# Routing and result gathers of a four-stage kernel: the step table computed first, one-pass one-hots, gathers by pick, resident down weights

## The chip, the cores and the metric

The kernel runs on one core of a Trainium2 chip. The metric is the device time of one execution in microseconds (us). The kernel before took 1208.69 us (median of 3 runs, 1207.71 to 1210.51).

## The reference

Four layers follow each other on 1024 tokens of 256 features, each with a residual and a layer norm: retention, a 4-bit feed-forward layer, attention with 32 heads, and a mixture of experts. The change is in the last one (and puts one transfer into the second). Biases and the clamps at 7.0 left out, the last layer is

```
logits = x @ gate_w.T + gate_b                       # 32 experts
topk_logits, topk_idx = jax.lax.top_k(logits, 4)
topk_weight = softmax(topk_logits)
xt = repeat(x, 4)[order]                             # rows sorted by expert
gate, up = ragged_dot(xt, w_gate, sizes), ragged_dot(xt, w_up, sizes)
activated = (up + 1.0) * gate * sigmoid(1.702 * gate)
outs = ragged_dot(activated, w_down, sizes)[inv]     # back to the tokens
y = sum(outs * topk_weight, axis=1); x = layernorm(x + y)
```

The inputs are fixed. Routed by this reference, the 4096 rows fill 50 windows of 128 rows (an expert with 526 rows fills five, one with 8 rows one).

## The kernel before, in words

The engines' programs are written out by hand, one function for each engine in each stage, and wait for each other on semaphores. `moe_stage` is the last stage. The names: `xa` is the normed attention output (256 features of 8 tiles of 128 tokens), `x_rows` its copy in memory, `xg` (which is `x_tok`) the gathered rows, `xsT` their transposes, `w` a ring of expert weights, `y_rows` the results in memory.

**Routing.** DVE takes the four best logits of each token (`sel`), PE counts them by expert (L1701) and ranks them (L1703, L1707). DVE turns ranks into places (`place`, `key`, `kept`, `pos`), splits a place into `high` (which tile of 128 sorted rows) and `low` (which row in it), and writes one-hots of both: `is_row` for each token tile and pick, `is_tile` for all at once, and `id_tile`, which is `is_tile` times the token's number. PE multiplies `is_row` by `id_tile`, 32 matmuls of 32 columns in float32 (L1715), which gives `ids`, the tokens in sorted order. POOL gathers `x_rows` by `ids`, one indirect DMA for each of 32 tiles (L1446).

**Step table.** After the one-hots DVE works out `where`: for each of 63 windows (32 tiles and 31 possible breaks) its first row and its expert. Windows behind the last occupied one point to a tile of zeros.

**Windows.** For window k PE transposes the gathered tile k+1 while there are any (L1731, up to k = 30), does gate and up (4 matmuls, L1747, the row offset from a register that PE loads from `where`), and the down product of window k-2 (L1758). DVE adds biases and multiplies (L1627, L1631, L1658), ACT does the activation (L1485) and copies the result to one of eight buffers `yb` (L1491). In the windows 8 to 15 DVE also works out, with seven small instructions each (L1604 to L1620), the place of each token's results (`wrow`) and their weights (`coef`).

**SP's queue.** SP issues 28 loads of an expert's three matrices (384 KB, L1414), then in iteration k one load for window k+28 and the store of result k-2 (128 KB, L1427). Each load has its expert read from `where` into a register ahead of it. ACT can copy result k only when the store of result k-8 has landed.

**End.** When all 63 stores have landed, POOL gathers the results, 32 indirect DMAs (8 token tiles by 4 picks, L1456) into a ring of 16. DVE adds a base (`b_down` by `coefT`, L1777, L1785, L1663) to `xa`, adds the gathered rows (L1672), and the final norm follows.

The ring of 16, `yb` and the activations lie in the memory of `is_row`, so the profile calls them all `m_is_row`. In the feed-forward stage and till the attention stage SP issues nothing.

Of the kernel before, what the change touches and what calls it, by code (L numbers as in the profile page):

```python
# [458 lines left out]
def ffn_stage(nc, ps, x_tok, xT_h, xT_l, ident, ffn, spent, d):  # L459

    with ExitStack() as ctx:
# [15 lines left out]
        block = ctx.enter_context(nc.Block())  # L477

# [827 lines left out]
def moe_stage(nc, ps, x_tok, ident, norm_in, spent, d, out):  # L1306

    with ExitStack() as ctx:
# [4 lines left out]
        y_rows = nc.dram_tensor("y_rows", (WINDOWS * P, D), F32).ap()  # L1313
        NX, NY, NG, NW = NT, 8, 16, 28
# [19 lines left out]
        is_row = sb("is_row", [P, NT, TOPK, P])  # L1334
        is_tile, id_tile = sb("is_tile", [P, NT, TOPK, TILES]), sb("id_tile", [P, NT, TOPK, TILES])
# [3 lines left out]
        where = sb("where", [P, 2], I32)  # L1339
# [6 lines left out]
        w = sb("w", [P, NW, 3 * D])  # L1346
        xsT = sb("xsT", [P, KD, ROWS + P])
        xT = xsT[:, :, 0:S]
        yg = is_row[:].rearrange("p t k n -> p (t k n)").rearrange("p (n c) -> p n c", c=D)
        yb = yg[:, 0:NY, :]  # L1350
        gate, glu, up, act_0, act_1 = (yg[:, NY + n, :].rearrange("p (j q) -> p j q", j=2) for n in range(5))
# [10 lines left out]
        is_row_done, id_chain, ids_mm, ids_done = (sem(n) for n in (  # L1362
            "is_row_done", "id_chain", "ids_mm", "ids_done"))
# [5 lines left out]
        w_loaded = [sem(f"w_loaded{j}") for j in range(NW)]  # L1369
# [5 lines left out]
        y_stored, yg_loaded = [sem(f"y_stored{j}") for j in range(NY)], [sem(f"yg_loaded{j}") for j in range(NG)]  # L1375
# [4 lines left out]
        chosen = sel[:].bitcast(F32)  # L1380

# [19 lines left out]
        def _(sp):  # L1401
# [9 lines left out]

            def load_weights(k):
                e = sp.value_load(where[k:k + 1, 1:2], min_val=0, max_val=NE - 1)
                sp.dma_start(w[:, k % NW, :], d["m_w"][bass.ds(e, 1)].rearrange("o p c -> (o p) c"))\  # L1414
                  .then_inc(w_loaded[k % NW], 16)

            sp.wait_ge(where_done, 2)
            for k in range(NW):
                load_weights(k)
            for k in range(WINDOWS + 2):  # L1420
                if k + NW < WINDOWS:
                    sp.wait_ge(down_mm, k + 1)
                    load_weights(k + NW)
                if k >= 2:
                    n = k - 2
                    sp.wait_ge(y_done, n + 1)
                    sp.dma_start(y_rows[n * P:(n + 1) * P, :], yb[:, n % NY, :]).then_inc(y_stored[n % NY], 16)  # L1427
            for t in range(NT):
# [5 lines left out]
        def _(pool):  # L1434
# [13 lines left out]
            pool.wait_ge(wrow_done, 1)  # L1448
            for j in range(NY):
                pool.wait_ge(y_stored[j], 16 * len(range(j, WINDOWS, NY)))  # L1450
            for t in range(NT):
                for k in range(TOPK):
                    n = t * TOPK + k
                    if n >= NG:
                        pool.wait_ge(sum_done, n - NG + 1)
                    pool.indirect_dma_start(yg[:, n % NG, :], None, y_rows,  # L1456
                                            bass.IndirectOffsetOnAxis(wrow[:, t, k:k + 1], 0))\
                        .then_inc(yg_loaded[n % NG], 16)
# [3 lines left out]
        def _(act):  # L1462
# [11 lines left out]
            act.activation(mineT[:], ps[0:NE, 4, 0:P], ACT.Copy).then_inc(mineT_done, 1)  # L1474

# [11 lines left out]
            def results(k):  # L1487
# [6 lines left out]
            for k in range(WINDOWS + 2):  # L1494
# [4 lines left out]
                if k >= 2:  # L1499
                    results(k - 2)  # L1500
            for th in range(NHALF):
                act.wait_ge(coefT_mm, th + 1)
                act.activation(coefT[:, th * HALF:(th + 1) * HALF], ps[0:NE, 6 + th, :], ACT.Copy)\
                   .then_inc(coefT_done, 1)

        @block.vector
        def _(dve):
# [22 lines left out]
            dve.tensor_tensor(sel[:], marked[:, :, 0:NE], logit[:, :, 0:NE], ALU.not_equal).then_inc(sel_done, 1)  # L1530
# [351 lines left out]
```

## Time and profile before

| | |
|---|---|
| median of 3 runs | 1208.69 us |
| the profiled execution | 1206.42 us, span 1204.6 us |
| PE busy | 1059.7 us (88%) |
| DVE busy | 796.5 us (66%) |
| last stage | from 994.0 us of the span to its end |
| routing up to the first gather | 1005.0 to 1032.4 us |
| 63 windows on PE | 1037.7 to 1150.0 us |
| gathers of the results and the final norm | 1150.4 to 1204.6 us |

The span is that of the traced instructions; the execution's own time is 1.8 us longer. A span or a duration says how long an engine was at work on a row; a wait is named with the engine or the transfer whose end came last before it. PEclk is the clock granted to PE, 1.00 being 2.4 GHz and 0.50 being 1.2 GHz.

### The profile page before, as it was taken

Reading aid. Unit: us, or ns where it says so; the run is one execution under the profiler, and the core shown is the slowest. Engines: PE = TensorE matmul, PEld = TensorE weight load, DVE = VectorE, ACT = ScalarE, POOL = GpSimd, SP = SyncE. Lnnn points to the kernel's source line nnn. Section 1 sums busy time; section 2 is a strip of 40 time slices with the busy share of each in tenths; the row PEclk is TensorE's granted clock in tenths of the full one; section 3 lists DMA queues with packets and bytes.
Section 4 is the critical chain, followed back from the end, with each engine's and each line's share of the span. In section 5 each row is a group of like instructions: output and inputs, shape, how many; then the busy total and the mean of one; then the engine's idle time right before and its main releaser. Section 6 shows DMA issues by size and latency. Waiting matters only on the chain. (4 is left out here: it accounts for less than half of the span.)

```text
span 1204.6 us, 22982 instructions
## 1 busy us (share of the span) xinstructions
PE 1059.7 (88%) x6411; PEld 922.8 (77%) x6411; DVE 796.5 (66%) x1874; ACT 597.4 (50%) x1763; POOL 570.3 (47%) x636
## 2 busy tenths in 40 slices
PE   6888967999999999999999999999999975769930
PEld 4765956888888887888888788888888865759920
DVE  3767656777767776767677667777777746266644
ACT  3003225666666665665667566666667631225410
POOL 0520025655566574657556556746655530531055
PEclk9776978999999999999999999999999995689965
DMA  9500010121001102110111210111101111999533
GB/s 280 134 1 1 1 53 10 26 64 26 20 19 54 27 19 74 20 24 22 54 22 25 65 28 19 54 27 20 27 19 27 22 24 46 327 387 324 174 100 105
DMA packets 55194, 83.45 MB, mean 69 GB/s; under 512 B 15088, under 2 KB 33520, under 8 KB 54032
## 3 DMA queue, kind: packets, MB, share of 16 engines
q1 hardware_dynamic: 50832, 72.40, 20.7%
q0 software_dynamic: 3072, 8.39, 2.2%
q8 instruction: 58, 0.95, 0.3%
q10 hardware_dynamic: 1152, 1.05, 0.3%
q14 instruction: 80, 0.66, 0.2%
HBM read 71.34 MB, written 10.49 MB: 68 GB/s over the span
## 5 line engine op out<-in xcount | busy, mean ns | idle before, releaser
L940 ACT ACTIVATE a_probs<-ps,a_nbias 128x128 f32<-128x128 f32 (+7 forms) x256 | 193.0, 754 | 154.8 <-DVE a_nbias L1054 153.5
L1054 DVE CUSTOM_DVE_ANT_0 ps<-ps,a_mask,a_nqrs 128x128 f32<-128x128 f32 (+7 forms) x256 | 206.9, 823 | 61.5 <-issue 37.1
L1066 DVE TENSOR_TENSOR a_pT_l<-ps,a_pT_h 128x512 fp32r<-128x512 f32 x288 | 185.2, 685 | 92.8 <-ACT a_pT_h L950 92.7
L812 POOL TENSOR_TENSOR a_qsum<-a_qrot 128x512 f32<-128x512 f32 x64 | 82.1, 1283 | 229.4 <-DVE a_qrot L704 229.4
L950 ACT ACTIVATE a_pT_h<-ps 128x512 fp32r<-128x512 f32 x288 | 160.1, 621 | 11.2 <-PE ps L1211 10.3
L1211 PE MATMUL ps<-ident,a_probs 128*128 128x128 f32 x1152 | 154.9, 274 | 4.8 <-DVE a_pT_l L1066 3.7
L1211 PEld LDWEIGHTS ps<-ident,a_probs 128*128 128x128 f32 x1152 | 130.2, 140 | 18.0 <-DVE a_pT_l L1066 8.0
L55 PE MATMUL ps<-a_kT_h,a_qT_h 128*128 128x512 f32 (+3 forms) x384 | 132.3, 345 | 12.1 <-DVE a_qT_l L1041 3.5
L56 PE MATMUL ps<-a_kT_l,a_qT_h 128*128 128x512 f32 (+3 forms) x384 | 133.3, 347 | 0.0
L57 PE MATMUL ps<-a_kT_h,a_qT_l 128*128 128x512 f32 (+3 forms) x384 | 133.1, 347 | 0.0
L55 PE MATMUL ps<-a_pT_h,a_v_h 128*128 128x512 f32 x288 | 126.1, 438 | 0.0
L57 PE MATMUL ps<-a_pT_h,a_v_l 128*128 128x512 f32 x288 | 113.8, 395 | 0.0
L56 PE MATMUL ps<-a_pT_l,a_v_h 128*128 128x512 f32 x288 | 113.7, 395 | 0.0
L826 POOL TENSOR_TENSOR a_oT<-a_oT,a_recip 128x512 f32<-128x512 f32 x64 | 99.7, 1558 | 16.9 <-ACT a_oT L987 11.7
L55 PEld LDWEIGHTS ps<-a_kT_h,a_qT_h 128*128 128x128 f32 x384 | 72.4, 189 | 32.6 <-issue 10.7
L837 POOL TENSOR_TENSOR a_oT_l<-a_oT,a_oT_h 128x512 fp32r<-128x512 f32 x64 | 85.0, 1329 | 9.6 <-POOL a_oT_h L833 7.6
L55 PE MATMUL ps<-a_wset_h,a_oT_h 128*128 128x256 f32 x256 | 77.8, 304 | 6.2 <-POOL a_oT_l L837 4.6
L56 PEld LDWEIGHTS ps<-a_kT_l,a_qT_h 128*128 128x128 f32 x384 | 72.5, 189 | 12.8
L987 ACT ACTIVATE a_oT<-ps 128x512 f32<-128x512 f32 x64 | 38.4, 601 | 86.4 <-PE ps L57 85.8
L1747 PE MATMUL ps<-m_xsT,m_w 128*128 x504 | 70.6, 286 | 10.7 <-issue 10.7
L57 PEld LDWEIGHTS ps<-a_kT_h,a_qT_l 128*128 128x128 f32 x384 | 72.6, 189 | 8.3
L918 ACT ACTIVATE a_square<-ps 128x128 f32<-128x128 f32 x256 | 67.2, 280 | 21.7 <-DVE a_qrot L704 20.8
(254 smaller groups left out, 2467.8 us busy)
## 6 DMA issues: line engine op xcount, KB each, us to landing
m_w<-in_m_w SPq DMA_DIRECT2D x63, 384.0 KB, 5.5
a_recip<-recip_rows SPq DMA_DIRECT2D x64, 256.0 KB, 3.7
a_wset<-in_a_wset SPq DMA_DIRECT2D x8, 1024.0 KB, 6.0
y_rows<-m_is_row SPq DMA_DIRECT2D x63, 128.0 KB, 4.0
r_xT<-in_xT SPq DMA_DIRECT2D x1, 1024.0 KB
x_tok<-in_x SPq DMA_DIRECT2D x1, 1024.0 KB
f_quant<-in_f_up_q SPq DMA_DIRECT2D x1, 1024.0 KB
f_scale<-in_f_up_scale SPq DMA_DIRECT2D x2, 512.0 KB
```

The lines of the kernel that those rows point to most:

```text
L55: pe.matmul(out, w_h, x_h, start=start, stop=False)
L56: pe.matmul(out, w_h, x_l, start=False, stop=False)
L57: return pe.matmul(out, w_l, x_h, start=False, stop=stop)
L812: pool.tensor_tensor(qsum[:], qrot[:, 0, :], qrot[:, 1, :], ALU.add).then_inc(q_sum, 1)
L826: pool.tensor_tensor(oT[:].rearrange("p (h q) -> p h q", h=SET), oT[:].rearrange("p (h q) -> p h q", h=SET), recip[:].rearrange("p (q h) - ...
L837: pool.tensor_tensor(oT_l[:, s % 2, :], oT[:], oT_h[:, s % 2, :].bitcast(F32), ALU.subtract)\
L940: act.activation(probs[:, s % 2, h, 0:L], score_bank(s, h), ACT.Exp, scale=-1.0, bias=nbias[:, s % 2, h:h + 1], accum_out=total[:, s % 2, ...
L950: act.activation(pT_h[:, u % FBUF, :], turn_bank(("p", s, kt)), ACT.Copy).then_inc(pT_hi, 1)
L1054: dve.tensor_tensor_reduce(out=score_bank(s, hh), in0=score_bank(s, hh), in1=mask[:, S - L:S], scale=nqrs[:, s % 2, hh:hh + 1], scalar=-MA ...
L1066: dve.tensor_tensor(pT_l[:, u % FBUF, :], turn_bank(("p", s, kt)), pT_h[:, u % FBUF, :].bitcast(F32), ALU.subtract).then_inc(pT_lo, 1)
L1211: end = pe.transpose(turn_bank(("p", s, kt))[:, h * P:(h + 1) * P], probs[:, s % 2, h, kt * P:(kt + 1) * P], ident)
L1747: last = pe.matmul(gu_bank(k)[:, a * P:(a + 1) * P], w[:, k % NW, a * D + c * NI:a * D + (c + 1) * NI], xsT[:, c, bass.ds(r, P)], start=(c ...
```

## The change

**Route.** DVE computes the step table directly behind the counts, ahead of `place`. `is_row` and `id_tile` become fp32r (they are written into the old activations' memory `xT_h`, `xT_l`), `id_tile` is made by ACT, eight pieces, and the token-number matmuls on PE stand behind the bias matmuls.

**Down weights.** All 32 experts' down matrices (4.2 MB) are loaded once into `w_down`, by one transfer that SP issues ahead of the window loads. The ring `w` holds gate and up alone (256 KB a load) and has 18 places. PE's register load reads two words of `where`, the row offset and the offset of the down weights.

**Results.** The gathers go by pick: pick 3 holds each token's lowest result row, pick 0 its highest. `need` holds, for each pick, how many windows have to be stored; POOL loads it into a register and waits for as many steps of `y_ready`. SP steps `y_ready` in iteration k for the result k-5, after it has waited for that store. Each gather has a place of its own in `yg`. Routed by the reference, the needs of picks 3, 2, 1, 0 are 39, 44, 48 and 50 of 63 windows. `y_rows` is zeroed by a transfer in the feed-forward stage. The base is computed in the windows 18 to 29 and added into `xa`.

```diff
+        @block.sync
+        def _(sp):
+            results.clear(sp, d)
...
+class ResultRows:
+    def __init__(self, nc, ctx):
+        self.rows = nc.dram_tensor("y_rows", (WINDOWS * P, D), F32).ap()
+        self.cleared = ctx.enter_context(nc.semaphore("y_cleared"))
+
+    def clear(self, sp, d):
+        sp.dma_start(self.rows.rearrange("(p n) c -> p (n c)", p=P), d["c_zero"].broadcast_to([P, WINDOWS * D]))\
+          .then_inc(self.cleared, 16)
...
-        NX, NY, NG, NW = NT, 8, 16, 28
+        NX, NY, NW = NT, 8, 18
...
+            sp.dma_start(w_down[:, 0:NE * P, :].rearrange("p n a -> p (n a)"), d["m_w_down"]).then_inc(down_loaded, 16)
...
+            LAG = 3
+            def stored_in_order(n):
+                sp.wait_ge(y_stored[n % NY], 16 * (n // NY) + 16)
+                sp.sem_inc(y_ready, 1)
...
                 if k + NW < WINDOWS:
-                    sp.wait_ge(down_mm, k + 1)
+                    sp.wait_ge(gu_mm, k + 1)
                     load_weights(k + NW)
                 if k >= 2:
                     n = k - 2
                     sp.wait_ge(y_done, n + 1)
                     sp.dma_start(y_rows[n * P:(n + 1) * P, :], yb[:, n % NY, :]).then_inc(y_stored[n % NY], 16)
+                    if n >= LAG:
+                        stored_in_order(n - LAG)
...
-            for j in range(NY):
-                pool.wait_ge(y_stored[j], 16 * len(range(j, WINDOWS, NY)))
-            for t in range(NT):
-                for k in range(TOPK):
...
+            for k in PICKS:
+                pool.wait_ge(need_chain, 3)
+                windows = pool.value_load(need[k:k + 1, 0:1], min_val=1, max_val=WINDOWS)
+                pool.wait_ge(wrow_done, NT + 1)
+                pool.wait_ge(y_ready, windows)
+                for t in range(NT):
+                    pool.indirect_dma_start(yg[:, k, t, :], None, y_rows,
                                             bass.IndirectOffsetOnAxis(wrow[:, t, k:k + 1], 0))\
...
+            for t in range(NT):
+                act.activation(id_tile[:, t, :, :], is_tile[:, t, :, :], ACT.Copy, scale=token[:, t:t + 1])\
+                   .then_inc(id_done, 1)
...
+                if k - BASE in range(1, 2 * (NT // 2), 2):
+                    q = (k - BASE) // 2
+                    dve.wait_ge(base_mm, q + 1)
+                    dve.wait_ge(x_stored, 16 * NT)
+                    dve.tensor_tensor(xa[:, 2 * q:2 * q + 2, :], ps[:, 6 + q % 2, :].rearrange("p (t n) -> p t n", t=2),
+                                      xa[:, 2 * q:2 * q + 2, :], ALU.add).then_inc(base_done, 1)
...
+            for k in PICKS:
+                for t in range(NT):
+                    dve.wait_ge(yg_loaded[t * TOPK + k], 16)
...
-                r = pe.value_load(where[k:k + 1, 0:1], min_val=0, max_val=ROWS)
+                _, at = nc.values_load_multi_w_load_instructions(where[k:k + 1, 0:2], engines=[mybir.EngineType.PE],
+                                                                 min_val=0, max_val=ROWS)
...
-                pe.matmul(y_bank(k), (act_0, act_1)[k // 2 % 2][:, k % 2, :], w[:, k % NW, 2 * D:3 * D], start=True, stop=True).then_inc(down_mm, 1)
+                pe.matmul(y_bank(k), (act_0, act_1)[k // 2 % 2][:, k % 2, :], w_down[:, bass.ds(e, P), :].rearrange("p n a -> p (n a)"), start=True, stop=True).then_inc(down_mm, 1)
```

The order on DVE around the places, before: `m_place` to `m_is_row` come first, the table (`m_steps` to `m_where`) last.

```order
L1537 TENSOR_TENSOR m_first<-m_cum,m_count 128x32
L1541 TENSOR_TENSOR m_place<-ps,m_first 128x256
L1543 SCALAR_TENSOR_TENSOR m_key<-m_place,m_sel 128x256
L1547 MAX m_kept<-m_key 128x8 x8
L1549 TENSOR_SCALAR m_pos<-m_kept 128x32
L1551 TENSOR_SCALAR m_low<-m_pos 128x32
L1552 TENSOR_SCALAR m_high<-m_pos 128x32
L1557 TENSOR_TENSOR m_is_row<-m_table,m_low 128x512
L1563 TENSOR_TENSOR m_is_tile<-m_table,m_high 128x1024
L1567 TENSOR_TENSOR m_id_tile<-m_is_tile,m_table 128x1024
L1557 TENSOR_TENSOR m_is_row<-m_table,m_low 128x512 x7
L1573 TENSOR_TENSOR m_steps<-m_count,m_table 128x256
```

The same place of the change, from the end of the table on (`xT_h` and `xT_l` are the memory of the one-hots of rows).

```order
L1597 TENSOR_SCALAR m_where<-m_owner 128x1
L1599 TENSOR_TENSOR m_row<-m_passed,m_table 128x1
L1600 TENSOR_TENSOR m_mine<-m_below 128x32
L1602 TENSOR_SCALAR m_where<-m_row 128x1
L1607 TENSOR_TENSOR m_place<-ps,m_first 128x256
L1609 SCALAR_TENSOR_TENSOR m_key<-m_place,m_sel 128x256
L1613 MAX m_kept<-m_key 128x8 x8
L1615 TENSOR_SCALAR m_pos<-m_kept 128x32
L1617 TENSOR_SCALAR m_high<-m_pos 128x32
L1618 TENSOR_SCALAR m_low<-m_pos 128x32
L1620 TENSOR_TENSOR m_is_tile<-m_table,m_high 128x1024
L1625 TENSOR_TENSOR xT_h<-m_table,m_low 128x512 x4
```

The table now stands ahead of `m_place`, `m_is_tile` ahead of all `is_row` pieces, and `m_id_tile` has left DVE.

On PE, one of the windows of the change in which the base is computed: the register load is followed by four register instructions (two before), the down product has one of its own, and two base matmuls (`m_b_down`) stand behind it.

```order
L1795 MATMUL ps<-m_xsT,m_w 128x128 x3
L1782 TENSOR_LOAD m_where
L1782 ISA x4
L1807 ISA
L1807 MATMUL ps<-m_w_down,m_act 128x256
L1834 MATMUL ps<-m_b_down,m_is_tile 128x256 x2
L1778 MATMUL ps<-ident,x_tok 128x128 x2
```

Before, those eight base matmuls stood behind all windows.

On POOL, before, the gathers of the results are one block behind those of the rows:

```order
L1446 DMA x_tok<-x_rows,m_ids 128x256 x32
L1456 DMA m_is_row<-y_rows,m_wrow 128x256 x32
L89 MEMSET mn_power 128x8
```

and in the change four blocks, each behind a register load of `need`:

```order
L1483 DMA x_tok<-x_rows,m_ids 128x256 x32
L1487 TENSOR_LOAD m_need
L1487 ISA x2
L1491 DMA m_yg<-y_rows,m_wrow 128x256 x8
L1487 TENSOR_LOAD m_need
```

The three further register loads stand between gathers.

## Rows read from the trace of the kernel before

**Rows 1.** The page's first line: the span.
```profile
span 1204.6 us, 22982 instructions
```

**Rows 2.** The chain in order of time: start, length, what (last stage).
```profile
1008.29 1.86 PE ps L1701 x8
...
1017.42 13.88 PE ps L1715 x64
...
1060.94 9.65 issue
...
1150.39 1.69 DMA y_rows<-m_is_row
...
1152.94 0.94 POOL m_is_row L1456
...
1192.06 2.75 DMA m_is_row<-y_rows,m_wrow
```

**Rows 3.** Timeline of the routing: start, length, engine, line, [idle before].
```profile
1011.96 0.42 DVE L1541 TENSOR_TENSOR m_place<-ps,m_first 128x256 f32<-128x256 f32 x1 [1.10 <-PE ps L1707]
...
1014.28 0.69 DVE L1557 TENSOR_TENSOR m_is_row<-m_table,m_low 128x512 f32<-128x512 f32 x1
...
1021.50 0.42 DVE L1573 TENSOR_TENSOR m_steps<-m_count,m_table 128x256 f32<-128x256 f32 x1
...
1023.57 0.15 DVE L1593 TENSOR_SCALAR m_where<-m_row 128x1 int32<-128x1 f32 x1
1024.74 33.98 SPq L1414 DMA_DIRECT2D m_w<-in_m_w  x31
...
1032.41 1.22 POOL L1446 DMA_INDIRECT x_tok<-x_rows,m_ids  x1 [30.85 <-DVE m_ids L1596]
```

**Rows 4.** Timeline of PE's gate and up: windows 0, 3, 16, 17, 19, 31, 32.
```profile
1040.06 1.92 PE L1747 MATMUL ps<-m_xsT,m_w 128*128 x8
...
1046.07 1.06 PE L1747 MATMUL ps<-m_xsT,m_w 128*128 x8
...
1079.58 1.15 PE L1747 MATMUL ps<-m_xsT,m_w 128*128 x8 [0.21 <-issue]
...
1082.07 1.15 PE L1747 MATMUL ps<-m_xsT,m_w 128*128 x8 [0.22 <-issue]
...
1086.32 1.06 PE L1747 MATMUL ps<-m_xsT,m_w 128*128 x8
...
1104.65 1.05 PE L1747 MATMUL ps<-m_xsT,m_w 128*128 x8
...
1105.97 1.05 PE L1747 MATMUL ps<-m_xsT,m_w 128*128 x8
```

**Rows 5.** Timeline of SP's queue in the windows: loads and stores.
```profile
1089.37 0.33 SPq L1414 DMA_DIRECT2D m_w<-in_m_w  x1
1089.75 0.43 SPq L1427 DMA_DIRECT2D y_rows<-m_is_row  x1
1090.94 0.33 SPq L1414 DMA_DIRECT2D m_w<-in_m_w  x1
```

**Rows 6.** The waits of the last stage and of SP: total, times, longest.
```profile
ACT m_is_row L1491 <- DMA y_rows<-m_is_row: 14.2, 6, 9.2
...
SPq L461 <- PEq L461: 64.7, 1, 64.7
```

**Rows 7.** Groups by line: busy, mean ns of one, idle before.
```profile
L1446 POOL DMA_INDIRECT x_tok<-x_rows,m_ids x32 | 31.3, 978 | 59.5 <-DVE m_ids L1596 30.9 <-PE ps L1731 24.7 <-issue 4.0
L1456 POOL DMA_INDIRECT m_is_row<-y_rows,m_wrow x32 | 30.6, 957 | 70.0 <-DMA y_rows<-m_is_row 60.5 <-issue 9.4
...
L1672 DVE SCALAR_TENSOR_TENSOR x_tok<-m_is_row,m_coef,x_tok 128x256 f32<-128x256 f32 x32 | 15.5, 485 | 19.5 <-DMA m_is_row<-y_rows,m_wrow 19.1
...
L1758 PE MATMUL ps<-m_w,m_is_row 128*128 128x256 f32 x126 | 38.5, 389 | 1.5 <-ACT m_is_row L1491 0.8 <-DVE m_is_row L1658 0.5
```

**Rows 8.** Throughput of the DMA engines from 0 to 60 us, 40 slices.
```profile
GB/s 0 74 415 412 393 212 339 367 353 359 402 396 218 218 200 208 325 313 191 210 195 209 293 284 293 263 201 82 258 411 169 33 0 0 11 5 0 0 0 0
```

More of the change, by code:

```diff
@@ L1333, in moe_stage @@
         pos, low, high = (sb(n, [P, NT, TOPK], I32) for n in ("pos", "low", "high"))
-        is_row = sb("is_row", [P, NT, TOPK, P])
-        is_tile, id_tile = sb("is_tile", [P, NT, TOPK, TILES]), sb("id_tile", [P, NT, TOPK, TILES])
+        is_row = [x[:, t // 2, t % 2 * HALF:(t % 2 + 1) * HALF].rearrange("p (k n) -> p k n", k=TOPK)
+                  for x in (xT_h, xT_l) for t in range(NT // 2)]
+        is_tile, id_tile = sb("is_tile", [P, NT, TOPK, TILES]), sb("id_tile", [P, NT, TOPK, TILES], F32R)
         ids = sb("ids", [P, TILES], U32)
@@ L1368, in moe_stage @@
         x_stored = sem("x_stored")
[L1369 removed]
+        most_done, most_tr, need_chain = sem("most_done"), sem("most_tr"), sem("need_chain")
+        w_loaded, down_loaded = [sem(f"w_loaded{j}") for j in range(NW)], sem("down_loaded")
         xg_loaded = [sem(f"xg_loaded{j}") for j in range(NX)]
@@ L1380, in moe_stage @@
         chosen = sel[:].bitcast(F32)
+        PICKS = range(TOPK - 1, -1, -1)
+        COEF_T, BASE, NEED = 18, 22, 32
         def x_bank(t):
@@ L1499, in _ @@
                 if k >= 2:
[L1500 to L1504, printed above, removed]
+                    copy_result(k - 2)
+                if COEF_T <= k < COEF_T + NHALF:
+                    th = k - COEF_T
+                    act.wait_ge(coefT_mm, th + 1)
+                    act.activation(coefT[:, th * HALF:(th + 1) * HALF], ps[0:NE, 6 + th, :], ACT.Copy)\
+                       .then_inc(coefT_done, 1)
         @block.vector
@@ L1709, in _ @@
             last.then_inc(rank_mm, 1)
-            pe.wait_ge(id_chain, 2)
-            for t in range(NT):
-                pe.wait_ge(is_row_done, t + 1)
-                for k in range(TOPK):
-                    last = pe.matmul(ps[:, 6, 0:TILES], is_row[:, t, k, :], id_tile[:, t, k, :],
-                                     start=(t == 0 and k == 0), stop=(t == NT - 1 and k == TOPK - 1))
-            last.then_inc(ids_mm, 1)
             pe.wait_ge(mine_done, 1)
@@ L1724, in _ @@
             pe.matmul(ps[:, 4, 2 * P:3 * P], b_up[:], mineT[:], start=True, stop=True).then_inc(bias_mm, 1)
+            for t in range(NT):
+                pe.wait_ge(id_done, t + 1)
+                pe.wait_ge(is_row_done, t + 1)
+                for k in range(TOPK):
+                    last = pe.matmul(ps[:, 6, 0:TILES], is_row[t][:, k, :], id_tile[:, t, k, :],
+                                     start=(t == 0 and k == 0), stop=(t == NT - 1 and k == TOPK - 1))
+            last.then_inc(ids_mm, 1)
             def transpose_rows(i):
```

204 lines of the change are left out of this document (108 added, 96 removed).

## The prediction, on record before the changed kernel ran

> **What bounds the kernel now.** The page gives the span, 1204.6 us [rows 1]. All that the change touches, but for one transfer, lies in the last stage, whose work is one chain that ends with the span. The reader is to see in the chain in order of time which engine holds it [rows 2], in the timelines how long each piece takes [rows 3 to 5], and in the waits why PE once stands still [rows 6].
>
> Routing: from the counts (1010.15) to the first row gather (1032.41) 22.3 us pass, 13.88 of them in L1715 alone [rows 2, 3]. The first window starts at 1040.06 [rows 4]. PE then takes 1.32 us a window without transposes (31 to 32), 1.55 with them ((1104.65 - 1086.32 - 1.32) / 11), 2.49 while DVE also works out result places (16 to 17) [rows 4], and stands still once for 9.65 us [rows 2]: ACT then waited up to 9.2 us for a result buffer to be stored [rows 6], because SP issued 31 weight loads in 33.98 us, from 1024.74 to 1058.7, ahead of the stores [rows 3]. Then the end: the first result gather starts at 1152.94, the last at 1192.06, 39.1 us for 32, and the span ends 12.5 us later [rows 2].
>
> **Routing, step by step.** The table moves ahead of the places. It took from 1021.50 to 1023.72 [rows 3], and starts now at about 1010.4, behind the counts and the copy of the counts, mixed with two small instructions. So `where` is ready at about 1013.0 instead of 1023.7, and `place` starts at 1013.0 instead of 1011.96, 1.0 us later. The one-hots of rows started 2.3 us behind `place` [rows 3]; now `is_tile`, twice the columns of their 0.69 us piece and so some 1.2 to 1.4 us, stands ahead of them, so PE's first token-number matmul comes at about 1017.2, where it came before at 1017.42: the delay is paid by the `id_tile` pass that ACT now does in pieces. The 32 matmuls are one-pass. The count matmuls are the same shape in fp32r and take 1.86 us for 8 [rows 2], 0.23 each, so 32 take 7.4 us, not 13.88. The bounds: no shorter than DVE's pace for eight `is_row` pieces, up to 8 x 0.69 = 5.5 us; no longer than 13.88. I take 7.4: a gain of 6.7. From the first row gather's start to window 0 it took 7.65 us [rows 3, 4], under loads of 384 KB every 1.1 us. With 256 KB I take 1.0 off, as a gather at the quiet end lands in 2.75 us [rows 2]. Window 0 starts 7.7 us earlier, at 1032.4 (bounds: 1029.5 and 1035).
>
> The 4.2 MB of `w_down` come ahead of the window loads. At the 390 to 415 GB/s of the densest slices [rows 8] they take 10.8 us from about 1000, so the loads that start at 1014 hardly meet them. Should they, the first windows' weights still have 18 us. Cost nothing. The 18 loads need 18 x 1.1 = 20 us of SP's time, to 1034, before the first store is due.
>
> **Windows.** Undisturbed, windows 0 to 19 would take 6.0 (0 to 3, at the lower clock) + 7 x 1.55 + 8 x 2.49 + 1.6 = 38.3 us, where they took 46.3 [rows 4]. I count the stall as gone, since SP is done with its first loads at 1034 and not at 1058.7: a gain of 8.0. Added to PE: eight transposes (a pair costs 1.55 - 1.32, so 0.9) and eight base matmuls of 256 columns; a down product, the same size, is two rows of 389 ns that overlap, so 0.39 to 0.78 each, and I take 0.43, 3.4 us in all, near the lower end since the window of 1.32 us must hold one beside its gate and up of 1.05 [rows 4, 7]. They lie on PE's path in windows 18 to 28: a loss of 4.3, say 4.4 with the handover. The four base additions on DVE, 512 columns like the 0.69 us piece [rows 3], fit beside a window's 1.55 us. Window 19 starts at 1070.7, window 31 at 1070.7 + 18.3 + 4.4 = 1093.4, window 43 at 1109.3.
>
> The wider register load adds three register instructions to a window on PE's sequencer. The trace has no duration for them; PE is fully busy before, so some slack hides two already. I take nothing (bounds: 0 and 0.2 us a window).
>
> **Where the gathers start.** Pick 3 needs 39 stored windows. SP counts the 39th (result 38) in iteration 43, behind the store of result 41, whose copy ends 1.75 us after window 43 starts. SP is slower than PE here: load and store repeat every 1.57 us [rows 5], with the added wait and step I say 1.68, against 1.32. Up to window 31 PE needs 1.9 on average, so SP keeps up; from then to window 43 it falls 12 x 0.36 = 4.3 us behind. With 0.5 for the issue and the count, and 0.86 from the landing to POOL's first gather as at the end before [rows 2], pick 3 starts at 1109.3 + 1.75 + 4.3 + 0.5 + 0.86 = 1116.7, 36 us earlier than 1152.94.
>
> By then the row gathers are long over and the other picks find their windows stored (44 comes 7 us later, the eight gathers take 10). So POOL is the bound from 1116.7 on: 39.1 us for 32 [rows 2], plus 0.5 since gathers beside windows took 978 ns against 957 [rows 7], plus three register loads between the picks. SP spends 0.77 us from the end of a store's issue to the next load, in which its register load lies [rows 5]; on POOL, with its waits, I say 1.1 each (bounds 0 and 1.5). The last gather starts at 1116.7 + 39.1 + 0.5 + 3.3 = 1159.6. DVE comes out of the windows at about 1136; 24 sums at 0.485 are done by 1148 and it then waits for gathers, and a sum with its statistics (0.93) is below their 1.25 us. The same 12.5 us follow: the span ends at 1172.2.
>
> Here a rule bears on the start of the gathers beside DVE. The row is the one above: 978 against 957 ns [rows 7], no lock to be seen. [...] By the row the 24 gathers beside windows cost 0.5 us, by the rule up to 0.29 us (a window's product) each, 7 us.
>
> **The zeroing** writes 8.3 MB in the feed-forward stage. SP is idle there for 64.7 us [rows 6], and the mask that it loads next is needed about 16 us later. Loads that read one source row for many partitions ran at 190 to 215 GB/s [rows 8]: 43 us, hidden. If the cover were gone it would cost what it overruns 80 us. No row shows memory to memory.
>
> **Sum.** 1204.6 - 1172.2 = 32.4 us less. Parts: start of window 0 -7.7, stall -8.0, base on PE +4.4, -1.3 out of the further 5.0 us that ACT waited for stores, an estimate [rows 6], and the gathers' start taken from behind window 62 to window 43's neighbourhood -23.6 (36.2 less the 12.6 that the earlier windows give), register loads and slower gathers +3.8. The profiled execution took 1206.42 us, so 1174.0 after; the median of the runs lies 2.3 above that, so 1176.
>
> **The rivals.**
> 1. Everything is nimbler: SP keeps pace (-4.3) and the register loads are hidden behind the descriptor work (-3.3). 1169. For it: SP's 0.77 us may be overlapped in part. Against: 1.57 against 1.32 is in the rows.
> 2. SP or PE slower in the windows. SP falls back to the eight buffers, 10.6 us behind instead of 4.3, or PE pays 0.2 us more in 43 windows (8.6): 1182 to 1185. For it: SP was behind by all eight buffers before. Against: it began there with 24 us of delay.
> 3. The port lock on the gathers beside windows: +7 us, 1183. The row of 978 ns speaks against.
> 4. The gathers still wait for the end (the needs come late or the count stalls on a store): only the front gains, 12 us, and 3 are lost: 1199.
> 5. Slower than before: the zeroing. If memory to memory ran so slowly that the mask is late by 33 us, 8.3 MB in over 114 us, below 72 GB/s, attention starts later by more than all gains. Against: the slowest dense slices are 190 GB/s. 1210 and up.
>
> **Chances.** The forecast (1171 to 1180) 0.5; rival 1 0.16; rival 2 0.18; rival 3 0.07; rival 4 0.04; rival 5 0.02; the rest for what I do not see. Faster by over 0.2% (about what a measurement can tell) 0.96, within 0.2% 0.01, slower 0.03. The range takes in rivals 1 to 3: 1166 to 1187.
>
> **What would show it.** The token-number matmuls near 7.4 us; window 0 near 1032; no wait of ACT for stores over 2 us; the first result gather near 1117 and the last near 1160, 1.25 us apart; DVE waiting for gathers at the end; SP's period in windows 31 to 43 near 1.68. The prediction is wrong if the first result gather comes behind window 48, if gathers beside windows take over 1.1 us, or if the attention stage starts late.

## The result, and the profile after

| | before | after | ratio, 95% interval |
|---|---|---|---|
| median of the runs | 1208.2 us (1206.7 to 1210.5) | 1188.5 us (1187.9 to 1190.2) | 0.9838 (0.9818 to 0.9857) |
| profiled execution: time, span | 1206.42, 1204.6 | 1190.24, 1188.4 | |

The change makes the kernel 1.6% faster, 19.7 us where about 32 were forecast, and 1188.5 lies above the range of 1166 to 1187. The page's first line answers to [rows 1]:

```profile
span 1188.4 us, 23212 instructions
```

The forecast span was 1172.2, so 16.2 us are to be found. First the front of the last stage, in the chain in order of time (start, length, what); it answers to [rows 2] and to the timeline in [rows 3]:

```profile
1013.67 1.88 PE ps L1749 x8
...
1022.06 7.00 PE ps L1769 x32
...
1030.17 1.22 POOL x_tok L1483
1031.39 0.30 issue
1031.69 3.93 DMA x_tok<-x_rows,m_ids
1035.73 0.69 PE ps L1778 x2
1036.42 1.71 PE ps L1795 x8
```

The reader is to see two things. The token-number matmuls take 7.00 us where they took 13.88, and from the start of the counts to window 0 (1036.21 in the timeline) it is 22.5 us, where the kernel before needed 31.8 (1008.29 to 1040.06) and the prediction had 24.1. But the counts start 5.4 us later than in the kernel before, so window 0 comes at 1036.2 and not at 1032.4. That is 3.8 of the 16.2.

The other 12.4 lie behind window 0. PE's timeline in the windows without transposes, against 1.32 us a window in [rows 4]:

```profile
1110.13 0.69 PE L1807 MATMUL ps<-m_w_down,m_act 128*128 x2 [0.56 <-issue]
1110.66 1.05 PE L1795 MATMUL ps<-m_xsT,m_w 128*128 x8
1111.95 0.69 PE L1807 MATMUL ps<-m_w_down,m_act 128*128 x2 [0.24 <-issue]
1112.48 1.05 PE L1795 MATMUL ps<-m_xsT,m_w 128*128 x8
...
1159.16 1.05 PE L1795 MATMUL ps<-m_xsT,m_w 128*128 x8
...
1161.03 1.05 PE L1795 MATMUL ps<-m_xsT,m_w 128*128 x8
```

The matmuls are as long as before (1.05 for gate and up), but a window takes 1.76 to 2.05 us, 1.86 in the median from window 36 on, and ahead of each down product PE idles and waits for nothing that the profile shows ("issue"). The waits of the last stage say how often (total, times, longest):

```profile
PEld ps L1807 <- issue: 25.1, 52, 0.8
...
PE ps L1807 <- issue: 13.0, 42, 0.6
```

ACT's wait for stored results, 9.2 us at once in [rows 6], is gone from this list, as forecast. From window 0 to window 62 PE takes 124.8 us (1036.21 to 1161.03) where the forecast has 102.1 (window 31 at 1093.4, then 31 windows of 1.325, less 1032.4).

Last the end: POOL's gathers, then DVE, in the timeline.

```profile
1129.21 0.95 POOL L1491 DMA_INDIRECT m_yg<-y_rows,m_wrow  x1 [45.10 <-SPq L1448]
1130.46 0.95 POOL L1491 DMA_INDIRECT m_yg<-y_rows,m_wrow  x1 [0.30 <-issue]
...
1165.90 1.28 POOL L1491 DMA_INDIRECT m_yg<-y_rows,m_wrow  x1 [0.30 <-issue]
1167.49 6.43 POOL L1491 DMA_INDIRECT m_yg<-y_rows,m_wrow  x1 [0.30 <-issue]
1174.22 0.94 POOL L1491 DMA_INDIRECT m_yg<-y_rows,m_wrow  x1 [0.30 <-issue]
```

```profile
1163.11 3.25 DVE L1718 SCALAR_TENSOR_TENSOR x_tok<-m_yg,m_coef,m_xa 128x256 f32<-128x256 f32 x8
1166.29 6.80 DVE L1718 SCALAR_TENSOR_TENSOR x_tok<-m_yg,m_coef,x_tok 128x256 f32<-128x256 f32 x17
1173.13 0.43 DVE L74 BATCH_NORM_STATS2 mn_stats<-x_tok 128x6 f32<-128x256 f32 x1
...
1179.16 0.43 DVE L74 BATCH_NORM_STATS2 mn_stats<-x_tok 128x6 f32<-128x256 f32 x1
```

The gathers start by the pick, at about window 45, 24 us earlier than in [rows 2], 1.25 us apart beside the windows. But DVE comes out of the slow windows only at 1163.1, when 27 of the 32 gathers have been written, and does 25 sums without a gap. It does not wait for a gather behind the windows; the end hangs on DVE and not on POOL. Beside these sums one gather takes 6.43 us.

### The profile page after: what moved, and what is told of

The parts are those of the page before. It is cut to its first block and busy times, and to the rows that moved or that the text cites. A ratio compares the mean times of both kernels' runs of the same rounds, so it can differ in the third digit from the quotient of the medians.

```text
span 1188.4 us, 23212 instructions
## 1 busy us (share of the span) xinstructions
PE 1064.1 (90%) x6380; PEld 918.0 (77%) x6380; DVE 790.3 (66%) x1878; ACT 604.8 (51%) x1771; POOL 576.4 (49%) x636
## 3 DMA queue, kind: packets, MB, share of 16 engines
q10 hardware_dynamic: 1152, 1.05, 0.3%
## 5 line engine op out<-in xcount | busy, mean ns | idle before, releaser
L830 POOL TENSOR_TENSOR a_oT<-a_oT,a_recip 128x512 f32<-128x512 f32 x64 | 99.8, 1559 | 17.1 <-ACT a_oT L991 11.6
L1038 DVE TENSOR_TENSOR a_qrot<-ps,a_cosw 128x512 f32<-128x512 f32 x64 | 44.1, 689 | 48.3 <-PE ps L57 35.6
## 6 DMA issues: line engine op xcount, KB each, us to landing
y_rows<-in_c_zero SPq DMA_DIRECT2D x1, 8064.0 KB, 28.7
```

Source lines behind the costliest of these rows:

```text
L830: pool.tensor_tensor(oT[:].rearrange("p (h q) -> p h q", h=SET), oT[:].rearrange("p (h q) -> p h q", h=SET), recip[:].rearrange("p (q h) - ...
```

## The experiments

Every ratio is to the kernel before, run on the same chip; the kernels in one paragraph's table were compared by these ratios. "Window 0 to 62" is from the start of the first to that of the last gate and up product in the trace.

### PE's register instructions

Read out of the built programs, PE's sequencer has these register instructions in one window of the kernel before: the load of the row offset, two that check its bounds, and two that work out addresses for the gate and up products: five. In the changed kernel there are eight: one load of two words, two that check each of them, one for the down product's address (which also waits for the act product), and two for gate and up. (The first two expectations below count nine, one too many.) The instruction counts of the pages agree: 23212 in the changed kernel, 252 fewer without the checks, which is four for each of 63 windows, and 126 more in the kernel before when it loads the second word.

The trace has these instructions too, under the lines of the register load and of the address arithmetic (engine, instruction, number; shortest, median and longest in ns; first and last start). First the kernel before, then the changed one:

```profile
L1735 PEldq TENSOR_LOAD <-m_where x63: 302/310/782, 1037.7 to 1145.1; - x63
L1735 PEldq FUSED_REGOPS  x63: 151/151/165, 1038.3 to 1145.5; - x63
L1735 PEldq SEQ_ASSERT  x63: 18/18/28, 1038.5 to 1145.7; - x63
```

```profile
L1782 PEldq FUSED_REGOPS  x126: 151/151/165, 1035.1 to 1159.9; - x126
L1782 PEldq SEQ_ASSERT  x126: 18/18/28, 1035.4 to 1160.1; - x126
L1782 PEldq TENSOR_LOAD <-m_where x63: 534/561/1007, 1034.4 to 1159.0; - x63
```

A load of one word takes 0.31 us, of two words 0.56; a check is a pair of 0.15 and 0.02; an address instruction takes 0.05 (0.051 in the median on L1807). By these rows the change adds 0.25 + 0.17 + 0.05 = 0.47 us of sequencer work to a window.

Theory S: the sequencer can't issue these beside the matmuls any more. Rival M: the down product reads its weights at an address from a register, from a big resident tile, and that access is what is slow. Rival S2: it is the one address instruction that stands behind the wait for the act product. Four kernels tell them apart.

**No checks behind the load** (four instructions fewer):

```diff
-                _, at = nc.values_load_multi_w_load_instructions(where[k:k + 1, 0:2], engines=[mybir.EngineType.PE],
-                                                                 min_val=0, max_val=ROWS)
+                _, at = nc.values_load_multi_w_load_instructions(
+                    where[k:k + 1, 0:2], engines=[mybir.EngineType.PE],
+                    skip_runtime_bounds_check_because="DVE clamps both words with a min", min_val=0, max_val=ROWS)
```

> The changed kernel with the four register instructions left out that check the two loaded words against their bounds (nothing else changes, the words are the same). Theory S (the register instructions of PE's own program set the pace of the windows: eight of them and a load took 1.86 us a window where the matmuls need 1.32): the pace without transposes falls by at least half of the excess, to 1.4 to 1.6 us, the last window ends 10 to 20 us earlier, the median is 1170 to 1180 us. Theory M (the pace comes from elsewhere, the down weights read from the large resident tile, or waits for DVE and ACT): the pace stays at 1.8 to 1.9 us and the median at 1187 to 1190 us.

**Down weights at a fixed place** (one instruction fewer, the checks kept; the down product uses the matrix of expert k mod 32, so the output is another):

```diff
-w_down[:, bass.ds(e, P), :]
+w_down[:, (k % NE) * P:(k % NE + 1) * P, :]
```

> The changed kernel with the down product reading a fixed slice of the resident tile (window k takes slice k modulo 32, so the down products are not the reference's). PE still loads and checks two words; only the one address instruction in front of the down product, which also carried a wait, is gone. Theory S with equal cost for each register instruction: 1.86 falls by one ninth of the 1.86 or so, to about 1.65 us, the median to 1178 to 1184 us. Theory S2 (it is the address instruction behind the wait that hurts, since the matmul can only be sent when it has been computed after the wait): the pace falls to 1.32 to 1.4 us and the median to 1165 to 1173 us. Theory M: unchanged, 1187 to 1190 us.

**Fixed place and one word** (the register instructions of the kernel before; again another output):

```diff
-                _, at = nc.values_load_multi_w_load_instructions(where[k:k + 1, 0:2], ...
-                return at
+                r = pe.value_load(where[k:k + 1, 0:1], min_val=0, max_val=ROWS)
+                return r, 0
```

> The changed kernel with the fixed slice of e2 (down products not the reference's) and a one-word load with its one pair of check instructions, so PE's windows hold the same register instructions as before the change. Theory S: the pace without transposes is back at 1.32 to 1.36 us, the first result gather starts near 1120 us of the span instead of 1129, and the median is 1165 to 1174 us. Theory M: the pace stays over 1.7 us, since the weights still come from the resident tile, and the median stays over 1184 us.

**The kernel before with a second word** loaded and checked, which nothing uses:

```diff
-                r = pe.value_load(where[k:k + 1, 0:1], min_val=0, max_val=ROWS)
-                return r
+                _, at = nc.values_load_multi_w_load_instructions(where[k:k + 1, 0:2], ...
+                return at[0]
```

> The kernel before with only this added: PE's register load reads both words of the step table and checks both (two register instructions more a window, the second word unused). Theory S: the pace without transposes rises from 1.32 us to 1.45 to 1.75 us, and with it the end by 6 to 20 us, median 1214 to 1228 us. Theory M: no change, 1207 to 1210 us.

**The kernel before without its checks** was run later, to see whether a check costs wherever it stands:

```diff
-                r = pe.value_load(where[k:k + 1, 0:1], min_val=0, max_val=ROWS)
+                _, (r,) = nc.values_load_multi_w_load_instructions(
+                    where[k:k + 1, 0:1], engines=[mybir.EngineType.PE],
+                    skip_runtime_bounds_check_because="DVE clamps the row with a min", min_val=0, max_val=ROWS)
```

> The kernel before the change, but with no check instructions behind PE's one-word register load. Theory (PE's sequencer has room for the instructions of one word, and only beyond it does each cost time): the windows from 31 on stay at 1.325 us, and the time is that of the kernel before within 0.2 per cent, at most 2 us less. Rival (each check instruction costs its 0.12 us wherever it stands): 0.25 us in each of the 31 later windows and as much in the earlier ones, a pace near 1.1 us and a time 8 to 15 us less.

| kernel | register instructions a window | window 36 on, us each (median) | window 0 to 62 | median | ratio (95%) |
|---|---|---|---|---|---|
| before | 5 | 1.325 | 107.0 | 1208.2 | 1 |
| before, no checks | 3 | 1.325 | 106.9 | 1207.5 | 0.9988 (0.9974 to 1.0003) |
| before, second word | 7 | 1.71 | 126.2 | 1228.1 | 1.0183 (1.0166 to 1.0200) |
| after | 8 | 1.86 | 124.8 | 1188.5 | 0.9838 (0.9818 to 0.9857) |
| after, fixed place | 7 | 1.75 | 121.4 | 1186.0 | 0.9824 (0.9799 to 0.9849) |
| after, fixed, one word | 5 | 1.325 | 103.3 | 1174.2 | 0.9747 (0.9722 to 0.9773) |
| after, no checks | 4 | 1.325 | 103.8 | 1176.1 | 0.9754 (0.9737 to 0.9770) |

The timeline of PE in the kernel without checks, the same place as above:

```profile
1110.31 0.60 PE L1808 MATMUL ps<-m_w_down,m_act 128*128 x2
1110.75 1.05 PE L1796 MATMUL ps<-m_xsT,m_w 128*128 x8
1111.64 0.60 PE L1808 MATMUL ps<-m_w_down,m_act 128*128 x2
1112.07 1.05 PE L1796 MATMUL ps<-m_xsT,m_w 128*128 x8
```

and of the kernel before with the second word, where the idle piece ahead of the down product appears with no other part of the change in it:

```profile
1138.67 1.05 PE L1748 MATMUL ps<-m_xsT,m_w 128*128 x8
1139.89 0.67 PE L1759 MATMUL ps<-m_w,m_is_row 128*128 128x256 f32 x2 [0.17 <-issue]
1140.39 1.05 PE L1748 MATMUL ps<-m_xsT,m_w 128*128 x8
```

What follows: up to five register instructions a window lie wholly beside the matmuls, and taking two away from five gives nothing that can be measured; from five to seven the later windows take 0.38 or 0.42 us more each, and with eight 0.53. The rows of the sequencer price this well: by their medians the second word adds 0.41 us to the kernel before, and the changed kernel has 0.45 us more than before with the fixed place and 0.47 as it is. They are no full account, as they leave out what lies between them: without the checks they still add up to 0.13 us more than before, at no cost. Which part fills the sequencer is not separated. The kernel without checks loads both words and runs at 1.325, so the longer load alone is not enough; but it is over half of the added 0.47 us, and all three slow kernels have both it and four check instructions. No kernel here has more than five register instructions without four checks among them, so that checks hold PE up in a way of their own, beyond their duration, is a rival left untested. The smaller step speaks against it: one address instruction less, with all checks kept, makes the windows 0.11 us shorter.

M falls: its access is in the kernel without checks too, at 1.325. So does S2: the instruction behind the wait is there as well, at no cost. Taken away from the full kernel it gives 3.4 us from window 0 to 62, and 1.4 thousandths of the time, inside the two intervals; that time, 1186.0, lies between what theory S (1178 to 1184) and M (1187 to 1190) had said. The Trainium skill (Perfetto Trace Analysis, on the sequencer loop) says that a sequencer pushes engine instructions into a queue and executes control instructions itself. The traces agree as far as they go: register work was free in the windows of 1.325 us, and with seven or eight such instructions PE idled on "issue".

### SP's checks

In the kernel without PE's checks SP became the slower one again: PE took 1.325 us a window, SP 1.64 to 1.67. So SP's check was taken away too, in the same way, on the load of the expert's number.

> The changed kernel with no bounds checks behind the two-word register load on PE, as in the run before, and none behind SP's one-word load of the expert number either. There, PE took 1.325 us a window from window 31 on, but SP repeated every 1.64 to 1.67 us, so that it stored results ever later than they were made, and the first result gather stood at 1120.9 in a span of 1173.9. Theory: the check instructions cost SP what they cost PE, about 0.1 us each, so its period falls to 1.4 to 1.5 us, it falls 2 to 3 us less behind, the first gather comes 2 to 3 us earlier in relation to window 31, and the time is 1173 to 1174, against 1176.1. Rival: SP's period is made of its two DMA issues and its waits, and the checks lie beside them: period 1.64 as before, 1176, no change.

The timelines of SP's queue without PE's checks, and then without SP's as well:

```profile
1114.34 0.33 SPq L1439 DMA_DIRECT2D m_w<-in_m_w_gu  x1
1114.72 0.43 SPq L1460 DMA_DIRECT2D y_rows<-m_yb  x1
1115.98 0.33 SPq L1439 DMA_DIRECT2D m_w<-in_m_w_gu  x1
```

```profile
1113.88 0.33 SPq L1441 DMA_DIRECT2D m_w<-in_m_w_gu  x1
1114.25 0.43 SPq L1462 DMA_DIRECT2D y_rows<-m_yb  x1
1115.26 0.33 SPq L1441 DMA_DIRECT2D m_w<-in_m_w_gu  x1
```

The period falls from 1.64 to 1.39, and from window 0 to the first gather it is 83.2 us instead of 87.6: the mechanism holds, the gain of 4.4 us was more than expected. (A check's two rows on SP are 0.152 and 0.018 us long, so what lies between them counts too.) Yet the time is the same, 0.9757 (0.9735 to 0.9778). The gathers started earlier and ended only 1.5 us earlier behind window 0, since one of them took 4.05 us beside DVE's sums:

```profile
1146.35 5.62 DVE L1720 SCALAR_TENSOR_TENSOR x_tok<-m_yg,m_coef,x_tok 128x256 f32<-128x256 f32 x14
...
1147.16 1.28 POOL L1493 DMA_INDIRECT m_yg<-y_rows,m_wrow  x1 [0.30 <-issue]
1148.74 4.05 POOL L1493 DMA_INDIRECT m_yg<-y_rows,m_wrow  x1 [0.30 <-issue]
```

DVE was then in the midst of 22 sums back to back, from 1143.19 to 1151.97, and the gather ended at 1152.8. The same 0.8 us lie between the end of the row of sums and the end of the longest gather in all seven kernels that have such a row (17 to 25 sums): the gather is held till the row is over, and the earlier it begins in the row, the longer it takes, from 1.67 us (no checks on PE) to 6.43 (the changed kernel). The expectation had left this out, and it asked for the next two kernels.

### DVE's sums inside the windows

In both, DVE adds a gathered piece behind the act product of each of the last windows, where it waited for PE anyway; SUMS is the first such window, 52 in the kernel without checks on PE and SP, 48 in the changed kernel as it is.

```diff
+            SUMS = 52
...
                    .scalar_tensor_tensor(out=(act_0, act_1)[...] ...).then_inc(act_done, 1)
+                if k >= SUMS:
+                    if k == SUMS:
+                        dve.wait_ge(base_done, NT // 2)
+                    add_pick(TOPK - 1 - (k - SUMS) // NT, (k - SUMS) % NT)
...
             for k in PICKS:
                 for t in range(NT):
+                    if (TOPK - 1 - k) * NT + t >= WINDOWS - SUMS:
+                        add_pick(k, t)
```

> The kernel with no checks on PE and none on SP's loads, and DVE adds the first 11 gathered pieces (all of pick 3, three of pick 2) one behind the product of each of the windows 52 to 62, instead of all 24 of picks 3 to 1 one after the other behind window 62. Without this edit the gathers started at 1119.8 and ended at 1163.1: 43.3 us for 32, where 31 distances of 1.255 make 38.9; one gather took 4.05 us, beside 22 sums that DVE did without a gap from 1143.2 on. Theory (DVE's sums, two operands from SBUF, hold off GpSimd's descriptor writing when they come back to back): with only some seven left to catch up the long gather is gone or below 2 us, the last gather comes 2.5 to 4 us earlier after the first one, the time is 1175 to 1177 against 1179.3 (ratio to the kernel before near 0.973). Windows may take 0.2 us more in the last 11, which the gathers do not wait for. Rival (the long gather waits for something else, its queue or a row not yet stored): it stays near 4 us, and the time does not fall.

> The changed kernel as it is, checks and all, but DVE adds the first 15 gathered pieces (pick 3 and seven of pick 2) one behind the product of each of the windows 48 to 62. In the changed kernel DVE comes out of the windows at 1163.1, does 24 sums back to back to 1173.1 and then eight sums with statistics, and one gather is held for 6.43 us beside them. Theory (behind slow windows the end hangs on DVE, which is waited for by all that follows, and on the held gather): DVE has 0.7 to 0.8 us of idle time in each of these windows, so the sums cost nothing there; behind window 62 nine sums are left before the last eight, the gathers run undisturbed to 1169, and the span is 1169 + 12.5 = 1181 to 1183 and the time 5 to 7 us less than the changed kernel's 1188.5: 1182 to 1184. Rival (the gathers are the bound in the tail anyway, the hold has another cause): less than 2 us.

Without checks: 1174.4 us, 0.9723 (0.9710 to 0.9736), against 0.9757 without the early sums. With the checks: 1182.2 us, 0.9797 (0.9777 to 0.9817), against 0.9838, some 5 us less. Both are as the theory had them (the first 0.6 us under its range), and the long gather is gone in both (1.08 us is the longest in the first, 1.22 in the second). DVE of the first, in the timeline, does seven sums and waits for gathers from then on:

```profile
1142.01 3.04 DVE L1664 SCALAR_TENSOR_TENSOR x_tok<-m_yg,m_coef,x_tok 128x256 f32<-128x256 f32 x7
1146.31 0.48 DVE L1664 SCALAR_TENSOR_TENSOR x_tok<-m_yg,m_coef,x_tok 128x256 f32<-128x256 f32 x1 [1.26 <-DMA m_yg<-y_rows,m_wrow]
```

The kernel without checks on PE and SP and with early sums has the lowest ratio of all here: 2.8% under the kernel before, 1.2% under the changed one.

### Parts of the change by themselves

All three start from the kernel without PE's checks (0.9754), where PE's windows are clean.

**All gathers behind the last window:**

```diff
-                pool.wait_ge(y_ready, windows)
+                pool.wait_ge(y_ready, WINDOWS)
```

> The kernel without the checks on PE, but every result gather waits until all 63 windows are stored, instead of as many as its pick needs. In the kernel without this edit the first gather starts at 1120.9, the last at 1161.2, and the span is 1173.9. Theory (the gathers beside the windows cost the windows nothing, so what the early start gains is its whole distance): the last store is issued near 1141 and landed near 1143, so the gathers run from 1143.5 to 1183, the span is 1195 to 1197 and the time 1197 to 1200, 22 us more. Rival: gathers beside windows slow the windows or are slower themselves, so that leaving them apart gives part of it back: first gather before 1140 or gathers under 1.2 us apart, and a time of 1185 to 1193.

1197.4 us, 0.9901 (0.9876 to 0.9926): 18 us more by the ratios, 24.1 by the spans of the profiled executions (1198.0 against 1173.9). The first gather starts at 1146.57, the distance stays 1.25. Behind window 0, in the traces, the first gather starts 24.2 us later and the span ends 22.6 us later. The start by the pick is worth most of its distance, and the windows do not pay for the gathers beside them: from window 0 to 62 it takes 105.8 us without them and 103.8 with them.

**Token-number matmuls in float32:**

```diff
-        is_tile, id_tile = sb("is_tile", [P, NT, TOPK, TILES]), sb("id_tile", [P, NT, TOPK, TILES], F32R)
+        is_tile, id_tile = sb("is_tile", [P, NT, TOPK, TILES]), sb("id_tile", [P, NT, TOPK, TILES])
...
-                    last = pe.matmul(ps[:, 6, 0:TILES], is_row[t][:, k, :], id_tile[:, t, k, :],
+                    last = pe.matmul(ps[:, 6, 0:TILES], is_row[t][:, k, :].bitcast(F32), id_tile[:, t, k, :],
```

> The kernel without the checks on PE, but the token-number matmuls in float32 again, as they were before the change, everything else of the routing as changed (table ahead of the places, the scaling by ACT). Theory of the prediction: the 32 matmuls take 13.9 us instead of 7.0, window 0 starts 6.9 us later, all behind it moves by as much, and the time is 1183 (1181.5 to 1184.5), against 1176.1. Rival: what follows has slack, since SP's first weight loads, the bias and the result places wait less, so that only part of it, under 4 us, reaches the end: 1180 or less.

The two halves take 7.00 and 7.01 us instead of 3.57 each; 0.9804 (0.9779 to 0.9830), so 6.0 us more by the ratios, and window 0 comes 6.1 us later behind the counts. The prediction's term of 6.7 is nearly met: what is saved here reaches the end.

**No base** (the transposes, the eight products with b_down and DVE's four additions are left out):

```diff
-                if COEF_T <= k < COEF_T + NHALF:
-                    th = k - COEF_T
...
-                if k - BASE in range(0, 2 * (NT // 2), 2):
-                    q = (k - BASE) // 2
...
```

> The kernel without the checks on PE, and without the base: the transposes of the coefficients, the eight products with b_down and DVE's four additions are left out, so that the output lacks that part. Theory of the prediction: they cost PE 4.3 us in the windows 18 to 28, everything behind them moves up by that, and the time falls from 1176.1 to 1172 (1171 to 1173). Rival (they run where PE waits anyway, behind the windows with result places or on the down products' waits): under 2 us, 1174.5 or more.

Between theory and rival: 1174.7 us, 0.9731 (0.9716 to 0.9746), 2.8 us less by the ratios. On PE the term was right and a little small: window 0 to 62 takes 98.8 us instead of 103.8, so 5.0 and not 4.3 or 4.4. Of that the end got about half, since here too a gather was held, for 4.05 us.

## Why the prediction was wrong

**The step that failed** is the sentence on the wider register load: "I take nothing (bounds: 0 and 0.2 us a window)", with the reason that PE is fully busy before, so that some slack hides two instructions already. Measured, it is 0.53 us in each window without transposes, and 21.0 us from window 0 to 62 (124.8 against 103.8 without the checks). The reasoning took its evidence for more than it is. A window of 1.325 us full of matmuls shows only that five instructions fit; it says nothing on a sixth. The kernel before with a second word shows that there was room for no two more. The bound of 0.2 was read from no row, and its premise, "The trace has no duration for them", is wrong: the rows of L1735 in the trace of the kernel before, shown above, have the load of one word (0.31 us) and its check (0.17). With as much again for the second word and 0.05 for the address instruction the upper bound would have been 0.53 us a window.

**What it cost at the end** is less than 21.0 us, because the gathers need only the windows of their pick: 93.0 us from window 0 to the first gather, against 87.6 without checks (1033.29 to 1120.91), 86.8 with fixed place and one word, and 84.3 forecast. But then a wait that the prediction had put on POOL turned up on DVE. Without the checks DVE leaves the windows early and waits for gathers, as forecast; with them it leaves late and its 32 sums are the tail. The span behind window 0 is 152.2 us in the changed kernel, 140.6 without checks (1173.9 less 1033.3), and 139.8 was forecast. With this one term out, the total behind window 0 is met within a microsecond, but that is luck in part: the first gather came 3.3 us later behind window 0 than forecast, and the register loads between the picks, taken at 3.3 us, cost nothing. The two misses cancel. Rival 2 named the mechanism, PE slower in the windows, but priced it by the same bound at 8.6 us and at 1182 to 1185; that is where the range fell short.

**Ahead of window 0**, the routing was right and a little better than forecast: 24.1 us from the start of the counts, and 22.5 measured; 7.4 us for the matmuls, and 7.00 measured; 7.65 less 1.0 from the first row gather to window 0, and 6.0 measured (1030.17 to 1036.21). That window 0 was 3.8 us late all the same comes from 5.4 us ahead of the counts. PE's timeline has the transposes with which the stage begins and the gate logits, 32 matmuls that the change does not touch:

```profile
1000.06 3.68 PE L1734 MATMUL ps<-ident,m_xa 128*128 128x128 f32 x16 [4.50 <-DVE m_xa L1552]
1003.53 6.88 PE L1742 MATMUL ps<-m_gate_w,m_xsT 128*128 128x32 f32 x32
```

The logits took 4.44 us before, at a granted clock of 0.86, and now 6.88 at 0.50, the lower of the two levels (1.2 GHz): 2.4 of the 5.4. In both kernels PE had idled for 4.5 us ahead of the transposes. In the kernel without checks they took 4.50. Over all profiled executions here, the logits took 6.9 us in 7 of 10 with the changed routing and in none of 3 with that of before. Another 2.8 us lie ahead of the transposes, which began at 997.29 before; they began at 997.3 to 998.7 in the three kernels with the old routing and at 995.8 to 1000.8, 999.3 in the median, in the ten with the new. Whether the change has a part in either or whether it is the execution's luck was not tried and stays open.

**The stall** of 9.65 us is gone, and no wait of ACT for stores is left. The term of 8.0 stands: the kernel without checks needs 103.8 us from window 0 to 62, where 102.1 were forecast.

**SP's period** without PE's checks is mostly 1.64, against 1.68 forecast, so SP does fall behind, as the step on the gathers' start says. But two steps took longer (2.74 and 1.97), and SP was 1.6 us behind already at window 31; the store of result 41 went out 6.85 us behind its copy (1119.66 against 1112.81), where 4.3 were forecast. That is most of the 3.3 us by which the first gather missed. In the changed kernel itself PE is the slower one, and SP waits for it.

**The gathers** come 1.25 us apart, as before. The register loads between the picks, for which 1.1 us each were taken, cost nothing: the first gather of pick 2, the ninth of all, waits 0.30 us like any other. POOL's sequencer runs ahead of its gathers; it had begun the last of the four loads by 1149.0, ten us ahead of the first gather that needs it (1159.38).

```profile
1139.22 0.94 POOL L1491 DMA_INDIRECT m_yg<-y_rows,m_wrow  x1 [0.30 <-issue]
...
L1487 POOLq TENSOR_LOAD <-m_need x4: 294/305/501, 1112.4 to 1149.0; - x4
```

This half of rival 1 came true, 3.3 us; it is less than what failed. Rival 3, the lock, did not show beside the windows of the changed kernel (0.95 us a gather, not 978 ns plus 0.29; 1.02 at most beside those of the kernel with fixed place and one word), and showed where it was not looked for, beside the sums behind window 62. The Trainium skill (SBUF — State Buffer, "Who interferes with whom") says that a DVE instruction with two SBUF inputs contends with a GpSimd instruction that reads SBUF. The sums have two such inputs, and the gathers take their row numbers from SBUF. The traces agree in that a gather was held beside the sums, but beside single products in the windows a gather mostly took 0.95 to 1.02 us, and what held one for up to 6.43 us was a row of 17 to 25 sums without a gap, to its end.

**The zeroing** was hidden, as forecast, and faster than the 43 us taken for it. The DMA issues have it (engine, line, KB each, us to landing):

```profile
y_rows<-in_c_zero SPq DMA_DIRECT2D x1, 8064.0 KB, 28.7
```

Rivals 4 and 5 are out: the gathers started by the pick, and attention's mask was loaded at 168.4 us, where it was at 169.9.

In sum: of the 16.2 us between the forecast span and that of the changed kernel, 3.8 lie ahead of window 0, 11.6 are what the checks' kernel differs by behind it (152.2 less 140.6), and 0.8 are left. In the medians, removing the checks is worth 10 us by the ratios (0.9838 to 0.9754).

## What to carry to other kernels

Look up in the trace what the register instructions of a loop body take on an engine's sequencer, loads, checks and address arithmetic, and price each new one by these rows: a full engine row shows that the present ones fit, not that there is room. Where a value is clamped by the program anyway, leave its bounds checks out of the tight loop. And when a chain ends in gathers written by GpSimd, spread DVE's sums over the time in which it waits, rather than doing them in one go beside the last gathers.

## What the runs showed of the hardware that was not expected

- PE's sequencer: up to five register instructions beside the matmuls of a window of 1.325 us cost nothing; seven made it 1.71 and 1.75, eight 1.86. A load of two words took 0.56 us of the sequencer, of one word 0.31, a check 0.17; the longer load without checks stayed hidden.
- On SP the two instructions of one check took 0.25 us of a period (1.64 to 1.39), 0.17 of it in their own rows, and there they were not covered.
- A gather's descriptor writing, 0.95 us alone, took 6.43 us beside DVE sums with two operands from SBUF that follow each other without a gap, 1.67 to 5.24 in six other kernels, and 1.22 or less once these sums were spread out. It was held across many DVE instructions, and ended 0.8 us behind the last of the row in all seven.
- One transfer from memory to memory, 8.26 MB, landed in 28.7 us, 288 GB/s, where loads of the densest slices before ran at up to 415 [rows 8].
